# First head group of an attention kernel: its nine value-stack loads issued on ScalarE's DMA queue

**Profile.** One profiled execution on the slowest core, in us unless ns is written; L12 is line 12 of the kernel. 1 busy time (PEld: TensorE's weight loads), 2 busy tenths in 40 slices (PEclk: granted clock), 3 DMA queues, 4 the chain that ended last, 5 costly groups with the idle time before them and its releaser, 6 DMA issues. The chain is left out here.

```text
span 215.0 us, 2747 instructions; the slowest of 8 cores (208.2 to 215.0 us)
## 1 busy us (share of the span) xinstructions
PE 151.0 (70%) x814; PEld 69.4 (32%) x814; DVE 135.0 (63%) x318; ACT 95.0 (44%) x228; POOL 92.2 (43%) x122
## 2 busy tenths in 40 slices
PE   7766960029397869789770978894889878978920
PEld 6422420014132332232220323331334545635610
DVE  2154885004896887985850698872588649999700
ACT  2013211021365677986860787889346213152100
POOL 5005496011885888797201313210537772543000
PEclk9996797555855888997998599999589999999985
DMA  6998721112853161140023001010000010000000
GB/s 127 198 263 242 266 69 48 39 55 58 244 116 107 36 127 22 37 105 15 23 57 81 0 24 32 0 30 15 0 0 0 25 36 2 0 0 16 30 21 20
DMA packets 13455, 13.90 MB, mean 65 GB/s; under 512 B 2439, under 2 KB 12033, under 8 KB 13441
## 3 DMA queue, kind: packets, MB, share of 16 engines
q1 hardware_dynamic: 13441, 13.74, 25.1%
HBM read 10.36 MB, written 3.37 MB: 64 GB/s over the span
## 5 line engine op out<-in xcount | busy, mean ns | idle before, releaser
L746 ACT ACTIVATE probs<-ps,neg_max 128x549 f32<-128x549 f32 x74 | 52.7, 717 | 38.4 <-DVE neg_max L1089 37.8
L1089 DVE TENSOR_REDUCE neg_max<-ps 128x1 f32<-128x549 f32 x74 | 51.5, 723 | 27.1 <-PE ps L921 26.9
L921 PE MATMUL ps<-v_stack,k_stack 96*128 96x512 bf16 (+3 forms) x168 | 33.7, 320 | 16.1 <-ACT probs L746 12.5
L938 PE MATMUL ps<-probs,q_scaled 128*32 128x293 f32 (+3 forms) x320 | 36.6, 476 | 10.0 <-POOL q_scaled L637 9.4
L964 PE MATMUL ps<-w_gate_up_t,c_quantised_t 128*103 128x384 f32 (+7 forms) x80 | 27.7, 485 | 1.6 <-ACT probs L746 1.1
L921 PEld LDWEIGHTS ps<-v_stack,k_stack 96*128 96x128 bf16 (+1 forms) x168 | 9.8, 107 | 44.6 <-ACT probs L746 36.1
L850 PE MATMUL ps<-wqkv,a_normed_t 128*128 128x512 f32 (+3 forms) x40 | 19.1, 628 | 2.2 <-DMA wqkv<-wqkv_dram 1.3
L938 PEld LDWEIGHTS ps<-probs,q_scaled 128*32 128x32 f32 (+1 forms) x320 | 10.1, 120 | 25.7 <-issue 11.9
L964 PEld LDWEIGHTS ps<-w_gate_up_t,c_quantised_t 128*103 128x103 f32 (+3 forms) x80 | 13.4, 180 | 12.7 <-issue 7.7
L626 POOL TENSOR_TENSOR rstd<-var_eps,minus_half 128x1 f32<-128x1 f32 (+4 forms) x10 | 5.5, 553 | 22.9 <-DVE var_eps L1014 22.7
L991 PE MATMUL ps<-w_down_t,h_quantised_t 128*103 128x256 f32 (+7 forms) x60 | 14.9, 389 | 0.1
(11 more groups left out here) (100 smaller groups left out, 219.1 us busy)
## 6 DMA issues: line engine op xcount, KB each, us to landing
split_scratch<-kv_parts SPq DMA_DIRECT2D x4, 384.0 KB, 3.9
w_raw<-w_rows_dram SPq DMA_DIRECT2D x2, 704.0 KB, 8.3
k_stack<-split_scratch SPq DMA_DIRECT2D x21, 51.5 KB, 2.5
v_stack<-split_scratch SPq DMA_DIRECT2D x21, 51.5 KB, 2.5
wqkv<-wqkv_dram SPq DMA_DIRECT2D x2, 384.0 KB, 5.8
tok_w_t<-tok_wt_dram SPq DMA_DIRECT2D x1, 768.0 KB, 8.5
w_raw<-down_rows_dram SPq DMA_DIRECT2D x1, 704.0 KB, 10.5
attn_scratch<-sums SPq DMA_DIRECT2D x16, 34.3 KB, 1.7
```

The costliest lines, as they stand in the source:

```text
L746: act.activation(pt[:, n, :], ps[:, 2 * BANK * (g % SLOTS):2 * BANK * (g % SLOTS) + T], ACT.Exp, bias=negmax[:, qi % 2, n:n + 1], accum_ou ...
L921: mm = pe.matmul(bank(2 * slot, rows, s0, s1, base), kstack[:, s, j, t0:t0 + rows], vstack[:, s, j, s0:s1], start=True, stop=True)
L938: mm = pe.matmul(ps[32 * j:32 * j + 32, SUMS + s0:SUMS + s1], qs[lo:lo + k, s, c, j, :], pt[lo:lo + k, n, s0:s1], start=(c == 0), stop=(c ...
L1089: dve.tensor_reduce(negmax[:, qi % 2, n:n + 1], ps[:, 2 * BANK * slot:2 * BANK * slot + T], AX_X, ALU.max, negate=True).then_inc(max_done, 1)
```

**Starting point.**

| | us |
|---|---|
| time, median of 3 runs (216.34 to 216.85) | 216.53 |
| span of the profiled execution, core 1, the slowest | 215.0 |
| spans of the eight cores | 208.2 to 215.0 |
| busy: TensorE, VectorE, ScalarE, GpSimd | 151.0, 135.0, 95.0, 92.2 |

**Task.**

```python
def ln(h): return (h - mean) / sqrt(var + 1e-5)          # rows of 256

h = concat([cls, patches @ W.T + b]) + pos               # 37 rows
h = concat([h, txt])                                     # 549 rows x 256, one image per core
n = ln(h)
q, k, v = (reshape(n @ Wx + bx, [16 heads, 16, 549]) for x in q, k, v)
attn = softmax(einsum("hdt,hds->hts", k, v) * temperature)
h = h + reshape(einsum("hdt,hts->hds", q, attn), [549, 256])
h = h + fp4_linear(silu(fp4_linear(ln(h), w_gate)) * fp4_linear(ln(h), w_up), w_down)
# fp4_linear rounds both operands to FP4, in blocks of 16
```

**Patch.** SyncE's step load_kv.0 keeps its nine key-stack loads and no longer issues the nine value-stack loads. A new step load_v.0 issues these on ScalarE, in the same sizes and the same order of heads and terms. It stands right behind load_kv.0 in the order, so on ScalarE it comes behind middle.2 and ahead of high.3; it waits for the same store of tile 0's parts as load_kv.0. Both still count into the head's semaphore first_in, on which the matmul of the head's first unit waits. The other four groups are loaded by SyncE as before.

```diff
@@ SCHEDULE, before the first attention unit
-         "load_kv.0 low.2 a_mean.4 proj_v.3>6 ...
+         "load_kv.0 load_v.0 low.2 a_mean.4 proj_v.3>6 ...
@@ SyncE, load_kv, qi == 0
                     for j in range(heads[0]):
                         r0 = first_row[0] + j * DH
                         for n, count in TERM_RUNS:
-                            for which, stack, m in ((0, kstack, TERMS_K[n]), (1, vstack, TERMS_V[n])):
-                                part = split_heads[2 * m + which:, r0:r0 + DH, :]
-                                part = part[0:1].to_broadcast([count, DH, T]) if which == 0 else part[0:2 * count - 1:2]
-                                sp.dma_start(stack[n * DH:(n + count) * DH, 0, j, 0:T], part).then_inc(first_in[j], 16)
+                            part = split_heads[2 * TERMS_K[n]:, r0:r0 + DH, :]
+                            sp.dma_start(kstack[n * DH:(n + count) * DH, 0, j, 0:T],
+                                         part[0:1].to_broadcast([count, DH, T])).then_inc(first_in[j], 16)
@@ ScalarE
+            def load_v(qi):
+
+                for k in needs[qi]:
+                    act.wait_ge(parts_stored[k], 16)
+                for j in range(heads[qi]):
+                    r0 = first_row[qi] + j * DH
+                    for n, count in TERM_RUNS:
+                        part = split_heads[2 * TERMS_V[n] + 1:, r0:r0 + DH, :]
+                        act.dma_start(vstack[n * DH:(n + count) * DH, 0, j, 0:T], part[0:2 * count - 1:2])\
+                            .then_inc(first_in[j], 16)
...
-            run({"move_normed": move_normed, ...
+            run({"load_v": load_v, "move_normed": move_normed, ...
```

More of the change, by code:

```diff
@@ L798, in move_h @@
                 moved.then_inc(emptied[b], 1)
-            run({"move_normed": move_normed, "high": split_high, "middle": split_middle, "move_q": move_q,
+            run({"load_v": load_v, "move_normed": move_normed, "high": split_high, "middle": split_middle, "move_q": move_q,
                  "w_grid": lambda r: grid_steps(w_of(r)), "move_w": move_w, "move_sums": move_sums, "move_x": move_x,
```

**Predicted.** The first attention unit's start, waiting for a value-stack load behind SyncE's issues, was taken to decide when the 74 units begin. It would come 1.8 us earlier, 1.7 lasting: 216.5 - 1.7 = 214.8 us, range 213.4 to 216.2.

**Outcome.** The edit cost 1.6% of the run time.

The changed kernel takes 220.41 us (median of 4 runs, 220.28 to 220.69), the kernel before 216.69 us beside it (216.34 to 217.12). The ratio is 1.016, 95% interval 1.0104 to 1.0216: slower by about 3.7 us, where 1.7 us less was forecast. The interval lies above 1, so the loss is clear of noise; whether it is more than 2% is not.

What follows compares the result with a forecast made beforehand.

Steps and rivals of the forecast that it cites:

- SyncE has three loads instead of six to issue for the first head: On SyncE before the first attention unit: only three key loads remain, so that unit starts at 46.8 instead of 48.6 us.
- ScalarE issues nine loads in time that it would idle away: On ScalarE before the queries' move: nine issues, about 5.5 us, fit into 12.90 us of idling; split moves to about 38.
- SyncE's key loads go out from 41.9 us as before: On SyncE behind the query load held 34.33 to 41.87 us: key loads at about 41.9, 42.6, 43.3, landed at 46.5.
- The way to the slower side: ScalarE's issues held like SyncE's query load, twice 7.54 us: first unit past 50 us, kernel 218 us; slower given 0.10.
- nearly all of a shift at the first unit lasts to the end: After the first unit nothing is tied to a fixed time: 1.7 of the 1.8 us gained reach the kernel's end.

**Why the prediction was wrong.**

The prediction was 214.8 us, range 213.4 to 216.2; the kernel took 220.41 us, against 216.69 us before.

**The main cause.** The nine value loads put 99 of their 288 rows on one DMA engine, the one that was working off a backlog of SyncE's transfers. They took turns with that backlog, and the query load issued behind it on SyncE was held 12.20 us instead of 7.54. The 4.66 us are 99 rows of 47 ns; where the turns are seen packet for packet, a value row puts the next piece of the backlog back by some 46 ns. On every core of both kernels the hold ended with 113 or 114 of the last store's 222 pieces still to come, so it is that engine's backlog on which the issue waited. SyncE's key loads come after that query load in its program, and TensorE's first unit comes behind the transposes of those queries, so the whole attention stretch began later.

**SyncE has three loads instead of six to issue for the first head: right.** A gain of 1.8 us was forecast for this, between the end of the query load's issue and the first unit; the traces show 6.72 us before and 5.00 us after, 1.72 us less.

**ScalarE issues nine loads in time that it would idle away: right.** They took 6.30 us (5.5 forecast), the split moved from 32.53 to 38.71 us, and ScalarE still waited 11.22 us for the queries. With the value loads cut into eighteen of 16 rows, ScalarE's split moved back to 41.28 us and the kernel was faster than the one before (ratio 0.9926).

**SyncE's key loads go out from 41.9 us as before: wrong, and this is the step that failed.** They went out from 46.41 us. The prediction took the 7.54 us for which the query load was held as a constant. It depended on what a DMA engine still had to do, and the change gave that engine more. The sum lacked a term of +4.66 us; -1.72 + 4.66 is +2.94 us at the first unit.

**The way to the slower side was the right worry in the wrong place.** The prediction named one way to a slower kernel: that ScalarE's issues would be held like SyncE's load, twice 7.54 us, with the first unit past 50 us and a time of 218 us. They weren't held (6.30 us for nine); the hold grew on SyncE. That the first unit did start past 50 us, at 51.36, is a coincidence and no support for that mechanism. The chance of 0.10 for slower was too low, because the question of what held that load for 7.54 us, while the core's DMA engines together moved 22 GB/s, wasn't put to the trace.

**What shows the cause.** With the same value bytes in 18 loads of 16 rows, which spread over 16 engines and leave 18 rows on the loaded one, the query load was held for 8.24 us. With the loads of one head alone on ScalarE, 33 rows, it was held for 9.10 us, 1.56 us more than before (33 x 47 ns = 1.55 us). With the transfers of 37, 102, 103 and 113 rows cut into a multiple of 16 and a rest, and the value loads on SyncE, the backlog was gone: the query load's issue took 0.34 us and the kernel 0.9464 of the time of the one before. With the value loads on ScalarE as well it took 0.945, no measurable difference between the two: without the backlog the move costs nothing that shows.

The Trainium skill ("DMA: Bandwidth & Descriptors", section "Why a DMA increments its semaphore by 16 and not by 1") states how a load's engines follow from its slowest dimension; by that rule the value loads of 3 x 16, 2 x 16 and 1 x 16 rows run on three, two and 16 engines. The completion marks in this trace agree (3 + 2 + 16 = 21 for a head).

**What stays open.** 2.94 us later at the first unit became 3.7 us at the end. The forecast that nearly all of a shift at the first unit lasts to the end could not be judged: unit by unit, the distance between the slowest cores of the two profiled executions is 2.6 to 2.8 us for the first eight exponentials, 0.6 us at the seventeenth, 4.6 us at the sixty-first and 3.5 us at the seventy-third; TensorE's mean granted clock was 0.79 in the last 46 us of attention (core 5) against 0.86 before (core 1). Whether the remaining 0.8 us come from the clock or from the steps falling otherwise between the units wasn't tried, and 1.0137 (2.94 us on top of the span of 215.0) lies inside the interval of the ratio. The hold ended each time with 113 to 116 pieces of the backlog to come, with packets of 512 B; what that point is for other packets or other queues wasn't tried.

**What to carry to other kernels.**

Where an issue of some microseconds stands in the DMA queue's timeline while the packets follow one another singly (22 GB/s here), look for transfers with a prime or otherwise awkward row count: here, cutting them into a multiple of 16 and a rest was worth 5% (ratio 0.9464). Before moving loads to a second queue, ask which engines they run on and what those still owe to the first queue: here the second queue's loads took turns with an engine's backlog and delayed what was behind it. Loads shaped to spread (16 rows on 16 engines, not 3 x 16 on three) were worth twice the issues here (ratio 0.9926 against 1.016).

**What the runs showed of the hardware that was not expected.**

- With nine value loads of 16 to 48 rows, one engine served two queues one for one where it could be read (41.6 to 45.0 us), a packet of 1098 B (about 46 ns) for one of 512 B (about 24 ns). With eighteen loads of 16 rows, the last single rows had 17 to 19 packets of the other queue between them.
- The query load's issue ended when 113 to 116 pieces of 512 B were left on the loaded engine, on every core of the four kernels that had the backlog (before, changed, value loads by 16 rows, first head alone).
- The number of issues did not set the hold, the spread of their rows did: 18 loads of 16 rows held SyncE's query load 8.24 us, nine of 16 to 48 rows 12.20 us.
- The queries landed 3.2 to 3.3 us after the end of their held issue in both kernels (15.4 - 12.20 and 10.8 - 7.54), so the hold is passed on in full.
